# Identity products in the waits of TensorE during the first tile of a cross-attention and gated-FFN kernel

### Which function is being tuned?

```python
def _xattn(x, y):                       # 8 heads of 32
    q, k, v = _heads(x @ Wq.T + bq), _heads(y @ Wk.T + bk), _heads(y @ Wv.T + bv)
    logits = jnp.einsum('bhqd,bhkd->bhqk', q, k) / np.sqrt(32) + causal
    ctx = jnp.einsum('bhqk,bhkd->bhqd', softmax(logits), v)
    return merge_heads(ctx) @ Wo.T + bo

def _ffn(x):                            # ternary weights, hidden size 1024
    h = silu(tlin(x, w1_w, w1_s)) * tlin(x, w2_w, w2_s)
    h = gelu(tlin(h, h1_w, h1_s)); h = gelu(tlin(h, h2_w, h2_s))
    return tlin(h, w3_w, w3_s)

x = x + _xattn(_layernorm(x), ctx_1024)
x = x + _ffn(_layernorm(x))
```

### Which lines change?

A new step, SPIN, makes TensorE multiply the 128x128 float32 identity by itself, `count` times, into bank 3 of the FFN banks, where nothing reads the result. It stands at four places of `FIRST` (20, 6, 8 and 28 products), and 22 stand before the wait for the attention's weights and 2 after the flag's product. The other engines skip the step.

```diff
--- before.py
+++ after.py
@@ -71,9 +71,10 @@
 
 FIRST = [
     ("KV", 0), ("T1", 0), ("ROUND", 0), ("ROUND", 1), ("Q", 0), ("CHECK", 0), ("CHECK", 1), ("ROUND", 2),
-    ("S", 0), ("S", 1), ("S", 2), ("ROUND", 3), ("S", 3), ("CHECK", 2), ("EXP", 0), ("EXP", 1), ("ROUND", 4), ("EXP", 2),
-    ("EXP", 3), ("PT", 0), ("CHECK", 3), ("PT", 1), ("ROUND", 5), ("CHECK", 4), ("PV", 0),
-    ("PT", 2), ("ROUND", 6), ("CHECK", 5), ("PT", 3), ("CHECK", 6), ("PV", 1), ("ROUND", 7), ("CHECK", 7), ("O", 0),
+    ("S", 0), ("S", 1), ("S", 2), ("ROUND", 3), ("S", 3), ("SPIN", 20), ("CHECK", 2), ("EXP", 0), ("EXP", 1), ("ROUND", 4),
+    ("EXP", 2), ("EXP", 3), ("PT", 0), ("CHECK", 3), ("PT", 1), ("ROUND", 5), ("CHECK", 4), ("SPIN", 6), ("PV", 0),
+    ("PT", 2), ("ROUND", 6), ("CHECK", 5), ("PT", 3), ("SPIN", 8), ("CHECK", 6), ("PV", 1), ("ROUND", 7), ("CHECK", 7),
+    ("O", 0), ("SPIN", 28),
     ("ROUND", 8), ("CHECK", 8), ("ROUND", 9), ("CHECK", 9), ("ROUND", 10), ("CHECK", 10), ("COUNT", 0),
     ("LN2S", 0), ("LN2A", 0), ("T2", 0), ("LN1S", 0), ("LN1A", 0), ("CTX", 0),
 ]
@@ -328,6 +329,11 @@
 
                 if general:
                     nc.tensor.drain().then_inc(sem_, 1)
+
+            def spin(count):
+
+                for _ in range(count):
+                    nc.tensor.matmul(fb[:, 3, 0:P], id32[:], id32[:], start=True, stop=True)
 
             def transpose_ln2(a):
                 pe.wait_ge(ln_ready[1], a + 1)
@@ -465,12 +471,16 @@
                         mm.then_inc(o_ready, 1)
                     if step == "T2" and f is not None:
                         transpose_ln2(a)
+                    if step == "SPIN":
+                        spin(n)
 
             pe.wait_ge(id_ready, 1)
+            spin(22)
             pe.wait_ge(att_w_loaded, 16)
             one_pass(None, 0, True, False)
             pe.wait_ge(row_summed, 1)
             nc.tensor.matmul(fb[0:1, 0, 0:1], inexact_row[:], ones[:], start=True, stop=True).then_inc(flag_summed, 1)
+            spin(2)
             pe.wait_ge(flag_ready, 1)
             count = pe.value_load(flag[0:1, 0:1], min_val=0, max_val=1 << 23)
             with pe.If(count > 0):
```

### What did one profiled run look like?

How to read it: one execution, slowest core, us unless ns; L and a number is a source line. 1 busy time by engine, 2 the same in 40 slices (tenths; PEclk the granted TensorE clock), 3 DMA queues, 4 the chain that set the end, 5 groups by cost and what they waited for, 6 DMA issues and landing times.

```text
span 1686.5 us, 22398 instructions
## 1 busy us (share of the span) xinstructions
PE 1636.5 (97%) x9090; PEld 1324.1 (79%) x9090; DVE 818.4 (49%) x1449; ACT 742.9 (44%) x1136; POOL 119.1 (7%) x120
## 2 busy tenths in 40 slices
PE   4599999999999999999999999999999999999998
PEld 3478888787887878888787887878888787887887
DVE  6663634637255463634637255462644636345331
ACT  5453543535344353543535345353443535345342
POOL 1100101001010100101001010100101001010000
PEclk7699999999999999999999999999999999999999
DMA  7100000000000000000000000000000000000000
GB/s 300 42 1 13 16 12 16 0 16 12 12 16 0 21 7 12 16 9 19 0 16 12 12 16 0 16 12 12 16 1 27 0 16 12 12 17 1 1 13 13
DMA packets 21094, 32.60 MB, mean 19 GB/s; under 512 B 976, under 2 KB 19408, under 8 KB 19536
## 3 DMA queue, kind: packets, MB, share of 16 engines
q1 hardware_dynamic: 21072, 32.30, 5.6%
HBM read 23.91 MB, written 8.39 MB: 19 GB/s over the span
## 4 chain that ended last, share of the span: by engine, by line
PE 86%; DVE 8%; issue 3%; ACT 2%; DMA 0%; POOL 0%; DVEq 0%; SPq 0%; POOLq 0%; ACTq 0%
PE ffn_banks L309 68%; PE att_banks L445 4%; PE att_banks L462 3%; PE att_banks L417 3%; PE att_banks L454 2%; DVE a_lo L607 2%; DVE a_f L602 2%; PE att_banks L410 2%; DVE mx L641 2%; DVE probs L637 1%; PE att_banks L405 1%; PE att_banks L399 1%; PE att_banks L336 1%; DVE stage L595 1%; PE att_banks L434 1%
## 5 line engine op out<-in xcount | busy, mean ns | idle before, releaser
L309 PE MATMUL ffn_banks<-a_hi,h_sb 128*128 128x512 f32 x1024 | 408.6, 399 | 0.0
L309 PE MATMUL ffn_banks<-b_hi,h_sb 128*128 128x512 f32 x1024 | 401.3, 392 | 0.0
L309 PE MATMUL ffn_banks<-a_lo,h_sb 128*128 128x512 f32 x1024 | 400.2, 391 | 0.0
L309 PE MATMUL ffn_banks<-b_lo,h_sb 128*128 128x512 f32 x1024 | 398.6, 389 | 0.0
L506 ACT ACTIVATE a_f<-ffn_banks,vec 128x512 f32<-128x512 f32 x128 | 88.2, 689 | 354.2 <-PE ffn_banks L309 354.2
L613 DVE TENSOR_TENSOR a_lo<-a_f,a_hi 128x512 fp32r<-128x512 f32 x128 | 88.6, 692 | 317.8 <-ACT a_hi L507 317.8
L309 PEld LDWEIGHTS ffn_banks<-a_hi,h_sb 128*128 128x128 f32 x1024 | 192.3, 188 | 46.0 <-issue 6.2
L613 DVE TENSOR_TENSOR b_lo<-b_f,b_hi 128x512 fp32r<-128x512 f32 x128 | 85.8, 690 | 286.1 <-ACT b_hi L507 286.1
L309 PEld LDWEIGHTS ffn_banks<-b_hi,h_sb 128*128 128x128 f32 x1024 | 192.3, 188 | 39.8
L309 PEld LDWEIGHTS ffn_banks<-b_lo,h_sb 128*128 128x128 f32 x1024 | 192.3, 188 | 39.7
L309 PEld LDWEIGHTS ffn_banks<-a_lo,h_sb 128*128 128x128 f32 x1024 | 192.5, 188 | 38.4
(11 more groups left out here) (81 smaller groups left out, 1942.6 us busy)
## 6 DMA issues: line engine op xcount, KB each, us to landing
x_in<-in_x SPq DMA_DIRECT2D x16, 512.0 KB, 3.8
stage<-in_h SPq DMA_DIRECT2D x8, 1024.0 KB, 14.2
out<-out_sb SPq DMA_DIRECT2D x16, 512.0 KB, 2.9
stage<-in_w SPq DMA_DIRECT2D x3, 1024.0 KB, 9.2
ctx_sb<-in_ctx_t SPq DMA_DIRECT2D x16, 154.0 KB, 2.2
w_att_sb<-in_w_att SPq DMA_DIRECT2D x1, 1024.0 KB, 7.2
vec<-in_vectors SPq DMA_DIRECT2D x1, 402.0 KB, 4.5
```

The lines of the kernel that those rows point to most:

```text
L309: mm = nc.tensor.matmul(psum, left, right, start=(k == 0 and part == 0), stop=(k == rows - 1 and part == 1))
```

### What were the times without the change?

| what | value |
|---|---|
| time, median of 3 | 1685.14 us (1684.50 to 1686.07) |
| profiled execution | 1688.33 us, its span 1686.5 us |
| PE busy | 1636.5 us, 97% of the span |
| VectorE (DVE) busy | 818.4 us, 49% |
| ScalarE (ACT) busy | 742.9 us, 44% |
| mean granted TensorE clock | 0.986 of full speed |
| PE busy in the first 100 us | 57.28 us |
| PE's waits in the first 95 us, longest | 9.5, 8.2, 6.4, 4.8 us |

### What was predicted before the run?

PE was taken to bound the whole span, but in the first 65 us a chain of weights' DMA, VectorE's checks and attention products up to the flag. Gains of 2.0 + 4.5 = 6.5 us gave 1678.6 us, range 1674.5 to 1682.5.

### Did it help?

About level: a run takes 0.35% less time than it did.

The changed kernel took 1680.67 us (median of 12 runs, 1679.00 to 1681.99) beside 1685.89 us for the kernel before in the same runs (1684.50 to 1688.90). The ratio is 0.9965, with a 95% interval of 0.9958 to 0.9973: 0.35% faster, 0.0035 x 1685.9 = 5.9 us (4.6 to 7.1 by the interval).

The account below looks back on a forecast made before the run.

Parts of the forecast that it names:

- The start: Before the attention's weights land: 22 products bring the projections of keys and values to full clock, about 2.0 us gained.
- The two waits of VectorE: First tile's attention: VectorE's waits of 3.17 and 1.48 us nearly all go with full-speed products, counted as 4.5 us.
- Nothing behind the flag: After the flag: the two products there are too short beside the layer norm's wait to keep the clock up; nothing counted.
- If the clock stays up behind the flag, 3 to 4 us more: Transposes and first FFN products after the flag: if the clock does stay up, 3 to 4 us more, outside the sum.
- The way to a slower time: First two queues: the clock never rises and they outlast their waits by about 1.6 and 2 us, giving 1688 us.

### Why was the prediction right, and where a step was not?

The forecast was 1678.6 us in a range of 1674.5 to 1682.5, and faster. The kernel took 1680.67 us, inside the range, with a ratio of 0.9965 (0.9958 to 0.9973), 5.9 us (4.6 to 7.1) where 6.5 were summed.

**The main cause.** The added products raise TensorE's clock from 1.2 to 2.4 GHz for the first tile's attention (granted clock 1.00 instead of 0.61 from 35 to 50 us), and its products shorten the chain to the flag on which all engines branch. The output product takes 3.72 instead of 5.52 us, VectorE's waits of 3.17 and 1.48 us vanish, and the flag's product starts at 57.67 instead of 64.45 us in the profiles. That it is the clock, and not the presence of more instructions, was shown by giving each added product one column instead of 128: the projection of the keys went back from 1.32 to 2.40 us, and the kernel took 1690.33 us, slower than before (ratio 1.0028). Why it was slower by as much as 4.7 us is open.

**The start: right.** The forecast gave 2.0 us to full-speed projections of keys and values. They went from 2.39 and 2.78 to 1.32 and 1.89 us, VectorE's first check of the rounded weights moved from 18.25 to 16.54 us, and with the 22 products at the start alone the kernel gained 2.0 us (0.5 to 3.5; ratio 0.9988).

**The two waits of VectorE: right in kind, the size somewhat large.** The forecast gave 4.5 us to the vanishing of its waits of 3.17 and 1.48 us before its last checks of the rounded weights. Both vanish in the profile after. But the three queues inside the attention, alone, gained 3.4 us (1.9 to 4.9; ratio 0.9980). Two things in the sum were not the same in every execution. It took the clock for granted up to the output product: with those three queues ahead of it that product took 3.72 us in the three profiles that also had the 22 products at the start, and 5.41 in the one without them, and there 1.14 us of the second wait stayed. And it read its terms from one execution, which was 2.4 us above its kernel's median. In the profile of an execution near the median (1685.82 us), with the code of the kernel before up to the output product, the projection of the values took 2.25 us and the waits were 3.17 and 1.14 us. The same sum over that profile is (2.39 - 1.21) + (2.25 - 1.89) + 3.17 + 1.14 = 5.9 us. How much of the shortfall each of the two makes is not shown, and the interval reaches the 6.5 us too.

**Nothing behind the flag: right within the noise.** The queues of 28 and 2 around the flag's product gave 0.9997 (0.9989 to 1.0006) alone, and leaving them out of the changed kernel cost 0.0008, less than the intervals tell apart. In the changed kernel's profile the clock is at 0.50 again by 58 us, and the second layer norm's transposes take 1.97 us as before. The profiles leave a small gain open: from the flag's product to the second tile's projection of the keys the three kernels with queues of 28 and 2 there (one of them of one-column products) took 16.6 us each, and the four with none there took 18.2, 18.4, 18.4 and 16.6.

**"If the clock stays up behind the flag, 3 to 4 us more": this step was not borne out.** With 38 products ahead of the flag's product and 20 behind it the clock stayed at 1.00 until 64.5 us, and the kernel was slower than the changed one, 1683.01 us (0.9981). Its two runs with the highest mean clock (0.997 and 0.996) took 1680.92 and 1681.25 us, no less than the changed kernel's median. The step priced the half-speed products and left out that TensorE, in order, must still read the flag and branch. The 20 products moved its reading of the flag from 58.1 to 60.0 us, the reading took 0.49 us, and the first transposes behind the branch came 3.8 us after its end, at 64.29 us, 2.09 us after TensorE's queue and their input were through and 1.64 us later than in the changed kernel (62.65). Just then the clock fell. What full speed there would give by itself stays untested. The Trainium skill, "Runtime: NRT & Kernel Launch", in "Instruction fetch mechanics", says that a taken branch to code that is not yet fetched stalls until a transfer brings it. This pause is consistent with it: in both profiles the DMA queues for instructions move two packets 1.1 to 1.4 us after the reading's end (at 61.6 and 61.9 us with the longer queues). But 2.4 us still pass between the second of them and the transposes, and no run here separates the fetch from the rest of the branch.

**The way to a slower time: met in part elsewhere.** The forecast named queues that never raise the clock and outlast their waits by 1.6 and 2 us, for 1688 us (added to the 1685.1 before, they give 1688.7). The first two queues of one-column products did that: the first ended at about 11.2 us while the weights land by 9.3 to 9.7 in the other profiles, the second made the transposes 2.1 us late, and the time was 1690.33 us. That this is near 1688 us is in part luck. In its profile the clock rose at 41.3 us, during the late transposes, the 2.1 us did not reach VectorE's checks, and the flag's product came only 0.76 us later than in the profile before. With 128 columns the clock rises inside the queue (the 22 products take 7.54 us), which is why the changed kernel escapes it.

### What carries over to other kernels?

Work that does nothing can pay where a short product stands in a chain behind a wait and runs at the lower clock: price it by the same product at full speed later in the trace, and put the filler directly ahead of it. Fit each queue into its wait at half speed or nearly so, and count everything that the engine must do in order after the queue, register reads and branches too, since a long wait hides it. A queue between a flag and the branch on it delays the reading of the flag: there the filler has to be short, however long the wait behind the branch looks. Time the parts one by one, and do not read a gain of a few us from two profiles: with the same code up to the output product, the flag's product started at 64.45 us in one profile and at 63.71 in another.

### What did the runs show that was not expected?

- The granted clock reads 1.00 from the start, but the first products are at half speed. In the changed kernel 6 added instructions are counted in the stretch 2 to 3 us and 11 in 8 to 9 us, both with clock 1.00, and in the kernel before the keys' projection at 9.54 us took 2.39 us against 1.21 later. The Trainium skill, "TensorE: Matmul & The Clock Gate", in "Part 1: The HAM clock gate", gives half rate as the default and idle state, and in "Seeing it yourself" says that recorded clock events have been seen to be unreliable; the durations here agree with both.
- A product of one column of float32 is no cheap filler: its instructions took a median of 352 ns, with weight loads of 333 ns, and through 8.7 us of them TensorE showed as busy while the granted clock stayed at 0.50.
- A queue that ends when the next data are ready can still delay the work on them: 2.09 us passed between the last added product and the transposes behind the branch, and 3.8 us between the end of TensorE's reading of the flag and these transposes.
- The clock rises at different places in executions of the same code: the projection of the values, in the three profiles whose code is the same up to it and that start it at 11.58 to 11.72 us, took 2.81, 2.25 and 2.78 us.
- Everything that these changes moved lies in the first 84 us: from the second tile's projection of the keys to the end, the profiles of all eight kernels take 1603.7 to 1603.9 us.
